# One weight chunk rounded in head 15 instead of feed-forward tile 1, the clip of a chunk apart from its subtraction, the first batch's norm parts one head later

### Which function is being tuned?

```
x = x + attention(layernorm(x))          # 16 heads, softmax(q k^T * scale) v, then wo
h = layernorm(x)
wq(w) = w.astype(float8_e4m3fn)          # the rounding that the chunks below make
gate = silu((h @ wq(gate_w)) * gate_scale)
up   = (h @ wq(up_w)) * up_scale
x = x + ((gate * up) @ wq(down_w)) * down_scale
```

### What does the change do?

`NC_HEADS` goes from 14 to 15, so that head 15 carries chunk 14. The feed-forward tiles now carry chunk 15 (tile 0), none (tile 1), and 16 to 23 (tiles 2 to 9). In head 15 VectorE rounds the chunk between the context and the additions of head 14's output, and clips and subtracts it after the sums of head 15; ScalarE has a latent between its halves. In the feed-forward, VectorE no longer rounds between `GT` and `FT`: it clips the chunk of the tile before, rounds the chunk of this tile, subtracts the one before, and then starts on `GT`. Chunks up to 18 are now loaded ahead of the turning of the next batch's queries. In batch 0 the parts of the next batch's first norm on VectorE begin in head 4 instead of 3.

```diff
-NC_HEADS = NH - 2
+NC_HEADS = NH - 1
...
 def ffn_chunk(c):
-    return NC_HEADS + c if c < NC_FF - NC_HEADS else None
+    if c == 0:
+        return NC_HEADS
+    return NC_HEADS + c - 1 if 2 <= c <= NC_FF - NC_HEADS else None
...
                     if first:
                         weight_chunk(NC_HEADS + 5)
-                        weight_chunk(NC_HEADS + 6)
                     key_rows(b + 1)
                     if first:
-                        for c in range(NC_HEADS + 7, NC_FF):
+                        for c in range(NC_HEADS + 6, NC_FF):
...
-                    head_step(i, base, k, ahead=False, chunk=chunk_of(i) if first else None, weights=first)
+                    head_step(i, base, k, ahead=False, chunk=chunk_of(i) if first and k == 0 else None, weights=first)
+                    if first and k == 1:
+                        round_half(chunk_of(i))
                     if not last:
                         latent(b + 1, k)
+                if first:
+                    round_rest(chunk_of(NH - 1))
...
-            def join_chunk(c):
+            def clip_chunk(c):
...
                 dve.tensor_scalar(f_clip, f_b16[k], 240.0, -240.0, ALU.min, ALU.max).then_inc(s["f_clip"], 1)
+
+            def join_chunk(c):
...
-                if chunk is not None:
+                if chunk is not None and i < NH - 1:
                     round_chunk(chunk)
...
                 context(n - 1, slice(0, S))
                 if rot is not None:
                     rot_lo(b, rot)
+                if chunk is not None and i == NH - 1:
+                    round_chunk(chunk)
...
-                if chunk is not None:
+                if chunk is not None and i < NH - 1:
+                    clip_chunk(chunk)
                     join_chunk(chunk)
...
-                start = 3
+                start = 4 if first else 3
...
                 sums_of_head(g, 1)
+                if first:
+                    clip_chunk(chunk_of(NH - 1))
+                    join_chunk(chunk_of(NH - 1))
...
                                              op0=ALU.add, op1=ALU.mult).then_inc(s["gt"], 1)
-                    if first and ffn_chunk(c) is not None:
-                        round_chunk(ffn_chunk(c))
                     dve.wait_ge(s["gt"], n + 1)
...
                 for c in range(NF):
-                    if first and c >= 1 and ffn_chunk(c - 1) is not None:
-                        join_chunk(ffn_chunk(c - 1))
+                    made = ffn_chunk(c - 1) if first and c >= 1 else None
+                    if made is not None:
+                        clip_chunk(made)
+                    if first and ffn_chunk(c) is not None:
+                        round_chunk(ffn_chunk(c))
+                    if made is not None:
+                        join_chunk(made)
                     tile_step(c)
```

More of the change, by code:

```diff
@@ L1117, in join_chunk @@
                 dve.tensor_scalar(f_clip, f_b16[k], 240.0, -240.0, ALU.min, ALU.max).then_inc(s["f_clip"], 1)
+            def join_chunk(c):
+                k = c % 2
                 dve.wait_ge(s["f_clip"], c + 1)
@@ L1363, in attention, with last_of_attention @@
                               weights=first, rot=N_ROT_FFN + 2 if first and i == 2 else None)
-            def last_of_attention(b, last):
+            def last_of_attention(b, last, first):
                 g, u = b * NH + NH - 1, b + 1
@@ L1449, in batch @@
                 attention(b, last, first)
-                last_of_attention(b, last)
+                last_of_attention(b, last, first)
                 x_lo(b + 1)
```

### What does the profiler show before the change?

The page is one execution under the profiler, slowest core; times in us unless marked ns, Lnnn a source line. Parts: engine busy times, 40 slices in busy tenths (PEclk is TensorE's granted clock), DMA queues, the critical chain, the costliest instruction groups (busy, mean ns, idle before and its releaser), DMA issues.

```text
span 2263.9 us, 36337 instructions
## 1 busy us (share of the span) xinstructions
PE 2212.1 (98%) x10940; PEld 1026.1 (45%) x10940; DVE 1573.5 (70%) x3310; ACT 1064.8 (47%) x2336; POOL 1013.6 (45%) x697
## 2 busy tenths in 40 slices
PE   6999989999999999999999999999999999999988
PEld 4444534445444454444544445444454445444444
DVE  7788776877467764777647776587755877567773
ACT  4676564554344542545425453355433554345532
POOL 4657365453354533555244542436334363343322
PEclk9999999999999999999999999999999999999999
DMA  7756325452164511645116451264514554144430
GB/s 258 165 119 142 94 72 122 106 122 65 29 136 107 125 46 25 151 105 122 46 36 146 105 119 43 52 137 104 121 24 91 117 114 93 24 102 108 104 63 19
DMA packets 703832, 219.78 MB, mean 97 GB/s; under 512 B 685520, under 2 KB 685776, under 8 KB 702672
## 3 DMA queue, kind: packets, MB, share of 16 engines
q1 hardware_dynamic: 703696, 218.09, 41.7%
HBM read 40.78 MB, written 8.39 MB: 22 GB/s over the span
## 4 chain that ended last, share of the span: by engine, by line
PE 85%; DVE 8%; issue 2%; DMA 2%; ACT 1%; SPq 1%; POOL 1%; DVEq 0%; POOLq 0%; ACTq 0%
PE bank L809 13%; PE bank L281 9%; PE bank L283 9%; PE bank L282 9%; PE scores L819 7%; PE scores L620 5%; PE bank L631 4%; PE bank L632 4%; PE bank L633 4%; PE scores L283 4%; PE scores L281 4%; PE scores L282 4%; PE scores L617 3%; DVE arena L1316 1%; PE bank L796 1%
## 5 line engine op out<-in xcount | busy, mean ns | idle before, releaser
L1513 POOL TENSOR_TENSOR arena<-arena 128x1024 f16<-128x1024 f32 x256 | 545.7, 2132 | 634.4 <-ACT arena L978 634.3
L976 ACT ACTIVATE arena<-scores,shift 128x512 f32<-128x512 f32 x512 | 357.6, 698 | 561.8 <-DVE shift L1296 550.5
L1316 DVE SCALAR_TENSOR_TENSOR arena<-bank,rden,arena 128x512 f32<-128x512 f32 x512 | 350.7, 744 | 145.9 <-PE bank L283 145.9
L1294 DVE TENSOR_REDUCE mx<-scores 128x1 f32<-128x512 f32 x512 | 353.4, 690 | 12.5 <-PE scores L283 7.6
L978 ACT ACTIVATE arena<-scores,shift 128x512 f16<-128x512 f32 x512 | 358.9, 701 | 0.0
L809 PE MATMUL bank<-arena,WFF 128*128 128x512 f16 x1408 | 320.0, 381 | 6.1 <-DVE arena L1405 4.1
L1573 POOL TENSOR_TENSOR arena<-arena 128x512 f16<-128x512 f32 x96 | 115.7, 1205 | 288.8 <-ACT arena L1037 288.8
L809 PEld LDWEIGHTS bank<-arena,WFF 128*128 128x128 f16 x1408 | 138.1, 98 | 173.8 <-DVE arena L1405 5.7
L1095 DVE SCALAR_TENSOR_TENSOR arena<-bank,arena 128x512 f16<-128x512 f32 (+1 forms) x263 | 176.4, 671 | 54.3 <-ACT arena L969 49.7
L281 PE MATMUL bank<-WVO,arena 128*128 (+1 forms) x512 | 194.0, 379 | 1.9 <-DVE arena L1095 1.8
L620 PE MATMUL scores<-arena 128*128 128x512 f16 x512 | 195.4, 382 | 0.0
(11 more groups left out here) (154 smaller groups left out, 3486.4 us busy)
## 6 DMA issues: line engine op xcount, KB each, us to landing
arena<-arena SPq DMA_TRANSPOSE x712, 2.7
arena<-w_ffn SPq DMA_DIRECT2D x24, 384.0 KB, 3.4
arena<-x SPq DMA_DIRECT2D x8, 1024.0 KB, 6.2
out<-arena SPq DMA_DIRECT2D x32, 256.0 KB, 2.0
arena<-x SPq DMA_DIRECT2D x14, 512.0 KB, 4.1
WVO<-w_o SPq DMA_DIRECT2D x4, 1024.0 KB, 5.8
arena<-w_nope SPq DMA_DIRECT2D x4, 768.0 KB, 14.7
arena<-down_scale SPq DMA_DIRECT2D x8, 256.0 KB, 3.3
```

The costliest lines, as they stand in the source:

```text
L976: act.activation(P32[:, t, :], SC[:, t, :], ACT.Exp, scale=EXP_SCALE, bias=shift[:, t:t + 1], accum_out=esum[:, par, t:t + 1]).then_inc(s[ ...
L1294: dve.tensor_reduce(mx[:, t:t + 1], SC[:, t, :], AX_X, ALU.max).then_inc(s["mxr"], 1)
L1316: dve.scalar_tensor_tensor(out=XR[:, t, :], in0=banks[t][:, :], scalar=rden[:, t:t + 1], in1=XR[:, t, :], op0=ALU.mult, op1=ALU.add).then_ ...
L1513: pool.tensor_tensor(PL[:, par, two, :], P32[:, two, :], PH[:, par, two, :], ALU.subtract).then_inc(s["pl"], 1)
```

### How fast was the old version?

| what | value |
|---|---|
| median of 3 runs | 2265.61 us (2261.4 to 2267.22) |
| the profiled execution's own time | 2265.74 us |
| its span | 2263.9 us |
| PE busy | 2212.1 us (98%) |
| DVE busy | 1573.5 us (70%) |
| ACT busy | 1064.8 us (47%) |
| POOL busy | 1013.6 us (45%) |

### What did the forecast say?

The prediction took TensorE to bound the kernel: 6.0 us of waits plus 2.8 of clock, 8.8, less 1.8 of new waits and 0.8 in head 15, gave about 6 us off: 2259.5 us, range 2255.5 to 2264.5.

### Did it help?

The kernel needs nearly the same time, 0.23% less.

The kernel after took 2261.11 us (median of 12 runs, 2258.89 to 2263.69) against 2267.03 us before (12 runs): 5.92 us less by the medians, a ratio of 0.9977 with a 95% interval from 0.9968 to 0.9986. The profiled execution took 2260.38 us, its span 2258.4 us.

What follows compares the result with a forecast made beforehand.

Steps and rivals of the forecast that it cites:

- the longest wait of TensorE, 3.48 us ahead of tile 3, ends a chain through chunk 15 in tile 1: Feed-forward tiles 1 to 3, batch 0: chunk 15's rounding delays FT, widening and tanh of tile 2; tanh some 3 us earlier.
- this wait shrinks to 0.5 us or less: TensorE's 3.48 us wait before tile 3's gate product: with tile 1 free of a chunk, it should be 0.5 us or less.
- the clock stays up, 2.8 us: Behind the wait ahead of tile 3: 16 matmuls took 6.31 us at half clock; full clock should save about 2.8 us.
- the 1.60 us wait for `FT` in tile 5 goes with the earlier load: Feed-forward: the 1.6 us FT wait, from a rounding that waited 2.28 us for its load, goes with the load issued earlier.
- 1.5 to 2 us of new waits: Later feed-forward tiles, mostly tile 4: rounding, clip and subtraction ahead of GT add 1.5 to 2 us of waits.
- head 15 costs 0.8 us: Head 15: the rounding meets GpSimd's subtraction; if held, head 14's additions and final values come 0.8 us later.
- later norm parts, 0 to 0.3 us: Heads of batch 0: beginning the next batch's first norm parts later gives 0 to 0.3 us.
- nearly all the time that TensorE loses to others in batch 0 lies in the first feed-forward tiles, 6.0 us: First feed-forward tiles of batch 0: TensorE waits 4.1 us for GT and 1.9 us for FT, 6.0 us together.

### Why was the prediction right, and the step that missed?

The measured outcome was 5.92 us less (2267.03 to 2261.11 us, ratio 0.9977, 0.9968 to 0.9986). The forecast was about 6 us less, 2259.5 us in a range from 2255.5 to 2264.5. Part of this agreement is luck, as the steps on new waits and on the clock show.

Main cause: feed-forward tile 1 of the first batch no longer has a weight chunk to round. With only the chunk moved to head 15 (and the norm parts one head later, which are worth nothing), and the old order and old loads kept, the kernel took 2264.48 us against 2267.81 (ratio 0.9984, 0.9975 to 0.9993), and the feed-forward part of batch 0 shrank from 90.57 to 86.31 us. Less the 0.77 us that the chunk costs in head 15, the move is worth 3.5 us. With the early loads of chunks 18 and 19 as well it took 2261.46 us (0.9971, 0.9960 to 0.9983), as much as the full change gains: these loads are the second, smaller cause, worth 1.55 us more of the feed-forward part.

- Step "the longest wait of TensorE, 3.48 us ahead of tile 3, ends a chain through chunk 15 in tile 1": right. Tanh of tile 2 was forecast some 3 us earlier; within the feed-forward it came 3.2 us earlier, and with only the chunk moved the wait was 0.94 us.
- Step "this wait shrinks to 0.5 us or less": this one missed. It stayed at 1.98 us. Tanh of tile 2 was done at 286.45, but `GT` of tile 2 began only at 288.56, behind a norm operation on 8 columns that took 1.13 us while GpSimd worked and the rounding of chunk 16, 1.47 us instead of 0.55. The forecast had put the price of the new order mostly at tile 4. With the rounding behind `GT` again the wait was 0.94 us, so about 1 us of it is the new order; in that kernel `GT` followed the norm operation, 1.12 us long, at once.
- Step "the clock stays up, 2.8 us": right on the clock and on the matmuls. The same 16 matmuls took 6.31 us before and 3.63 after, 2.68 us less; the granted clock from 290 to 292 us went from 0.50 (1.2 GHz) to 1.00 (2.4 GHz). The Trainium skill, "TensorE: Matmul & The Clock Gate", section "What's actually happening", says that TensorE's clock falls to 1.2 GHz after idle time. The trace agrees for the 3.48 us before. That the 2.68 us are a gain of their own is not shown. In the kernel before, the next tile waited another 0.65 us for `GT` of tile 3; with only the loads early, the same matmuls were 1.00 us faster and that wait was 1.00 us longer (1.65 us). What tile 4 gained is that `GT` of tile 3 came earlier: counted from the transposes, its gate product started at 27.28 us before and at 23.51 after, 3.77 us less. After the change, where the wait ahead of tile 4 is 1.04 us, matmuls as slow as before would cost about 2.68 - 1.04 = 1.6 us, an estimate from these rows.
- Step "the 1.60 us wait for `FT` in tile 5 goes with the earlier load": right. The load of chunk 18 was issued at 288.67 instead of 302.42 us, and tile 5's wait is gone. Alone the early loads were worth only 1.30 us in the feed-forward part (ratio 0.9993, 0.9984 to 1.0002).
- Step "1.5 to 2 us of new waits": too small. The waits that are there after the change sum to 3.02 us (1.98 and 1.04). Terms that the sum had left out made up for it, which is luck: 6.0 - 3.0 us of waits and 2.7 us of faster matmuls are 5.7 of the 6.53 us by which the feed-forward got shorter, and the other 0.8 us were not in the sum. A matmul of 512 columns is 0.38 us long in the timeline and the next one starts 0.22 us after it, so each break in the matmuls delays the next start by some 0.16 us more than the idle time shown. The waits for `GT` and `FT` were four before and are two now: 2 x 0.16 = 0.3 us. Two more breaks, ahead of 303.72 and 310.94, showed only 0.09 us of idle time each, too short for the waits view, and are gone: 2 x (0.16 + 0.09) = 0.5 us.
- Step "head 15 costs 0.8 us": right, 0.77 us from the scores of head 14 to the transposes. The five kernels with the chunk in head 15 have 25.84 to 25.86 us there, the three without it 25.09. The rounding began at 254.45 and took 2.20 us, held by GpSimd's subtraction from 254.10 to 256.23, and head 14's additions began 0.8 us late behind it.

The rounding in head 15 is this pair in the timeline after:

```profile
254.10 2.13 POOL L1531 TENSOR_TENSOR arena<-arena 128x1024 f16<-128x1024 f32 x1 [0.37 <-ACT arena L979]
254.45 2.20 DVE L1113 TENSOR_SCALAR arena<-arena 128x768 fp8e4<-128x768 f32 x1
```

It ends 0.42 us after GpSimd's operation. The Trainium skill, "SBUF — State Buffer", section "Who interferes with whom", says that a VectorE instruction that uses both of its port pairs, and one with two inputs in SBUF beside a GpSimd instruction that reads SBUF, contends for the pair shared with GpSimd; where both pairs are in use, the first to issue holds the shared one for its whole instruction and the other waits. The trace agrees for the rounding, and for the norm operation with two inputs in SBUF, begun at 286.01, which ended 0.03 us after the GpSimd operation that had begun at 285.95.

- Step "later norm parts, 0 to 0.3 us": with them back in head 3 the kernel took 2261.91 us (0.9978, 0.9967 to 0.9989); nothing that can be measured.
- Step "nearly all the time that TensorE loses to others in batch 0 lies in the first feed-forward tiles, 6.0 us": overstated. The same view of the kernel before lists 9.1 us in all; the largest part that was left out lies in the heads:

```profile
PE bank L281 <- DVE arena L1095: 1.8, 3, 1.3
```

Its longest wait, 1.29 us at 108.00, stands at 0.36 to 0.41 us in the other three profiles with the norm parts begun in head 3, and it made no difference to the sum: from head 0 to head 14 the profiles before and after differ by 0.21 us.

The new order of clip, rounding and subtraction ahead of `GT` is no cause of the gain: alone on the kernel before it gave 2268.87 us against 2267.60 (1.0004, 0.9995 to 1.0014). It makes the early loads necessary once the chunk is moved: with the old loads put back into the kernel after, the rounding of chunk 18 waited 3.92 us for its load ahead of `GT`, TensorE sat idle for 3.50 us, the clock fell, and the kernel took 2266.56 us (0.9991 of before, 0.9982 to 1.0000). Whether the order gains anything beside the other two parts stays open: the feed-forward part took 84.04 and 84.01 us in two profiles with it and 84.76 in one without, but the whole times don't show it.

### What carries over to other kernels?

When a chain of side work on several engines ends in a wait of the bounding engine, find the one place where taking a piece out shortens the whole chain; moving pieces about within the chain only moved the wait here (6.0 us of waits became 8.6). Before work is put ahead of the operation that frees a bank, see that its load is there and that GpSimd is not busy beside it, since that operation then inherits both waits. Look at the matmuls behind an idle time of TensorE too (behind 3.48 us they took 2.68 us more), but count that as a loss only as far as TensorE would not have waited anyway: ahead of the next tile, 1.00 us of faster matmuls became 1.00 us of longer wait. Where no wait followed, behind the late load of chunk 18, idle time and slow matmuls made 3.50 + 1.68 of the 5.44 us lost.

### What did the runs show of the hardware?

The clock held behind some waits and fell behind others: at full clock, 16 matmuls took 3.63 us behind 1.98 and 2.41 us of idle time; behind 3.13, 3.47 and 3.50 us they took 5.31 us, and behind 3.48 us 6.31 us. Two kernels with nearly the same wait (3.48 and 3.47 us, the second with only the loads moved) differ by 1.00 us in the same 16 matmuls, so the loss is not fixed by the wait alone.

The part ahead of head 0, the same code in every kernel here, ended at 60.83 to 64.54 us in the eight profiles: 3.7 us of difference, over half the effect under study. The part from batch 1 to the end, the same code too, took 1902.18 to 1905.47 us. Differences of spans between single profiles must be split by marks before they are read. The kernel with only the new order shows it: its span (2263.7 us) is as short as that of the kernel before (2263.9), though its feed-forward part was 1.25 us longer, since its first part ended 2.45 us earlier; the parts behind it were 1.40 us longer and the heads 0.40 us shorter.
